# A drain on GpSimd behind the last chunk of the context, in a gated cross-attention with a mixture of experts

## What was changed

One line is added to GpSimd's program in slot 378, between the wait for its last split and the constants of the tail. By its name, a drain lets the engine finish what it has been given before its program goes on. All other engines' programs are the same.

```diff
                 if g == NT * B - 6:
 
                     pool.wait_ge(ctx_split, NC * B)
+                    pool.drain()
                     pool.memset(zero_rows, 0.0).then_inc(tail_consts, 1)
                     pool.memset(ones_wide, 1.0).then_inc(tail_consts, 1)
                     pool.iota(tile_no_i, pattern=[[1, 1]], base=0, channel_multiplier=1).then_inc(tail_consts, 1)
```

## What the kernel has to compute

```python
x = x + tanh(g_xattn[0]) * xattn(layernorm(x), ctx)      # x: 32x100x256, ctx: 32x1444x256
    # Q = q Wq.T + bq; K = ctx Wk.T + bk; V = ctx Wv.T + bv     (16 heads of 16)
    # softmax(Q K.T / 4) V, then Wo and bo
x = x + tanh(g_ffn[0]) * ffn(layernorm(x))
    # probs = softmax(x Wr + br); top 3 of 12 experts, ew = softmax of the top values
    # out += mask_e * w_e * (relu(x w1[e] + b1[e]) w2[e] + b2[e]),  256 -> 640 -> 256
    #        w_e: mean of ew over the rows that chose expert e
    # phi = sigmoid(relu(mean over rows(out) Wp1 + bp1) Wp2 + bp2)
    # out * (1 - 0.8 * (phi > 0.7))
```

## Where the time went without the edit

| what | value |
|---|---|
| time, median of 3 runs | 2171.48 us (2168.44 to 2171.71) |
| the profiled execution: time, span | 2175.21 us, 2173.5 us |
| TensorE busy | 2088.7 us (96%) |
| VectorE busy | 1458.1 us (67%) |
| ScalarE busy | 1307.3 us (60%) |
| GpSimd busy | 878.8 us (40%) |
| granted TensorE clock, mean | 0.979 of full speed |

### Profiler output for the unedited kernel

One profiled execution on the slowest core, in us unless ns is written; L12 is line 12 of the kernel. 1 busy time (PEld: TensorE's weight loads), 2 busy tenths in 40 slices (PEclk: granted clock), 3 DMA queues, 4 the chain that ended last, 5 costly groups with the idle time before them and its releaser, 6 DMA issues. The chain is left out here.

```text
span 2173.5 us, 63929 instructions
## 1 busy us (share of the span) xinstructions
PE 2088.7 (96%) x24158; PEld 1851.8 (85%) x24158; DVE 1458.1 (67%) x3319; ACT 1307.3 (60%) x3073; POOL 878.8 (40%) x1283
## 2 busy tenths in 40 slices
PE   6999999999999999999999999999998499999995
PEld 5788888888888888888888888888887399999994
DVE  5777777777777777777777777777775333333333
ACT  2466666666666666666666666666665377777771
POOL 5434444444444444444444444444431133343331
PEclk9999999999999999999999999999999799999997
DMA  6555555555555555555555555555547644333334
GB/s 169 149 139 139 139 138 144 136 141 134 135 139 146 141 136 138 136 137 141 141 142 140 139 136 145 140 137 138 136 127 254 198 116 114 61 61 59 60 56 136
DMA packets 215087, 288.53 MB, mean 133 GB/s; under 512 B 83416, under 2 KB 146748, under 8 KB 214524
## 3 DMA queue, kind: packets, MB, share of 16 engines
q1 hardware_dynamic: 176684, 208.02, 35.5%
q0 software_dynamic: 31184, 68.44, 14.1%
q10 hardware_dynamic: 6912, 7.99, 1.3%
HBM read 100.74 MB, written 41.29 MB: 65 GB/s over the span
## 5 line engine op out<-in xcount | busy, mean ns | idle before, releaser
L689 DVE TENSOR_REDUCE max_part<-max_ps 100x1 f32<-100x512 f32 x1508 | 972.7, 654 | 349.0 <-PE max_ps L999 322.8
L556 ACT ACTIVATE probs<-score_ps 128x400 f32<-128x400 f32 x1498 | 735.5, 503 | 410.4 <-PE score_ps L982 400.1
L982 PE MATMUL score_ps<-q_stack,k_stack 97*128 97x200 f32 (+1 forms) x2996 | 598.7, 282 | 2.8 <-DVE max_part L689 1.2
L999 PE MATMUL max_ps<-k_stack,q_stack 96*100 96x512 f32 x1508 | 584.9, 388 | 1.3 <-DVE max_part L689 1.0
L982 PEld LDWEIGHTS score_ps<-q_stack,k_stack 97*128 97x128 f32 (+1 forms) x2996 | 463.5, 183 | 68.2 <-issue 30.3
L477 POOL TENSOR_TENSOR ctx_hi<-ctx_raw,zero_col 128x256 fp32r<-128x256 f32 (+1 forms) x384 | 213.3, 586 | 616.6 <-PE v_ps L1013 603.9
L1052 PE MATMUL pv_ps<-probs,v_ones 128*17 128x100 f32 x12288 | 304.8, 250 | 5.8 <-ACT pv_out L571 3.4
L1052 PEld LDWEIGHTS pv_ps<-probs,v_ones 128*17 128x17 f32 x12288 | 257.4, 98 | 51.9 <-issue 37.0
L482 POOL TENSOR_TENSOR ctx_lo<-ctx_raw,ctx_hi 128x256 fp32r<-128x256 f32 (+1 forms) x384 | 258.9, 705 | 7.5
L999 PEld LDWEIGHTS max_ps<-k_stack,q_stack 96*100 96x100 f32 x1508 | 252.6, 168 | 8.2 <-DVE max_part L689 4.1
L614 ACT ACTIVATE k_hl<-k_ps,bk_c 128x512 fp32r<-128x512 f32 (+1 forms) x192 | 127.2, 662 | 208.7 <-PE k_ps L1030 189.4
(11 more groups left out here) (203 smaller groups left out, 2633.2 us busy)
## 6 DMA issues: line engine op xcount, KB each, us to landing
k_stack<-k_hl SPq DMA_DIRECT2D x496, 128.0 KB, 2.6
ctx_raw<-in_ctxT POOLq DMA_DIRECT2D x63, 512.0 KB
k_stack<-k_hl SPq DMA_DIRECT2D x496, 64.0 KB, 2.5
k_stack<-k_hl SPq DMA_DIRECT2D x252, 105.0 KB
w_all<-in_w SPq DMA_DIRECT2D x24, 640.0 KB, 8.8
ctx_raw<-in_ctxT POOLq DMA_DIRECT2D x32, 420.0 KB
k_stack<-k_hl SPq DMA_DIRECT2D x252, 52.5 KB
x_t<-rows_by_expert SPq DMA_DIRECT2D x86, 134.5 KB
```

The source lines that it names most:

```text
L556: act.activation(probs[0:tw, n % PROBS, :], score_bank(n)[0:tw, 0:UH * SQ], ACT.Exp, scale=SCALE).then_inc(exp_done, 1)
L689: dve.tensor_reduce(max_part[b % 2][:, h, j:j + 1], max_bank(m)[0:SQ, 0:CW[j]], AX.X, ALU.max).then_inc(max_read, 1)
L982: ins = pe.matmul(score_bank(n)[0:TW[i], 2 * SQ * p:2 * SQ * (p + 1)], k_stack[b % 2][:, 2 * u + p, 128 * i:128 * i + TW[i]], q_stack[b % ...
L999: pe.matmul(max_bank(m)[0:SQ, 0:CW[j]], q_stack[b % 3][0:96, h // 2, SQ * (h % 2):SQ * (h % 2) + SQ], k_stack[b % 2][0:96, h // 2, k0[j]:k ...
```

## A guess before measuring

TensorE was taken to set the pace where the drain stands; 0.1 to 1 us more on GpSimd would fit in 17 us of idle time, adding 0 us at the end: likeliest 2171.5 us, range 2167 to 2176 us.

## Timing with the edit

The kernel needs nearly the same time, 0.21% less.

The median fell from 2171.56 us to 2166.14 us over 22 runs of each, by 5.4 us. The ratio of the change to before is 0.9979, with a 95% interval of 0.9973 to 0.9985; it is the ratio of the means, without one run of before that took 4057.79 us. The ratio stands for a gain of 4.6 us, its interval for 3.3 to 5.9 us (0.0015 and 0.0027 of 2171.56 us).

A forecast was written before the change was run, and what follows sets the result against it.

The forecast's parts named there:

- TensorE sets the pace where the drain stands: Between 1600 and 1650 us: TensorE is busy 49.95 of 50 us at a granted clock of 1.00, GpSimd 9.85 us.
- GpSimd has idle time for it: Behind the tail memsets, ending at 1613.54 us: GpSimd idles 16.98 us; ScalarE needs them only 31 us after they are done.
- the drain finds the engine empty and takes 0.1 to 1 us: Before the first tail memset: GpSimd's last subtraction is over at 1612.85 us; drain estimated from memsets of 0.13 to 0.32 us.
- The sum: Whole program: 0.1 to 1 us more on GpSimd, 17 us of idle time to take it, 0 us at the end.
- the change removes and moves nothing: GpSimd's program: only one instruction is added, between the wait for the last split and the first tail memset.
- The rival: At the added drain: waiting for outstanding DMAs lasts say 40 us, delaying ScalarE 9 us, about 2180 us; slower by over 0.2%: 0.08.

## Afterwards

### Why the prediction was wrong

**That TensorE sets the pace where the drain stands, and that GpSimd has idle time for it: right.** TensorE is busy 49.96 of 50 us there after as before, and the memsets come 3.4 us later behind the split without anybody waiting for them.

**That the drain finds the engine empty and takes 0.1 to 1 us: wrong.** It took 3.33 us, with GpSimd's last subtraction already done. No row of the timeline of before priced a drain, but the same profile held one: GpSimd's own at the end of the attention stage took 4.32 us, and the first operation behind it had 6.59 us of idle time charged to that line. The sum took its price from memsets of 0.13 to 0.32 us, which stand next to the drain and, as it turned out, say nothing of its length.

**That the change removes and moves nothing, so that the sum is 0 us at the end: this is the step that failed.** It followed the drain forward to the next waits and found room, but did not ask what the later drain of the same engine would have left to do. The added drain shortens the one at the end of the attention stage, which all engines pass before the experts, from 4.32 us to 1.03 us. There GpSimd arrives last (its drain begins at 1729.7 us before, 2.5 us behind that of the next to last engine), all other engines wait for it, and the experts start when its drain ends. That is 3.29 us on the path, and it is the main cause of the measured gain of 4.6 us (interval 3.3 to 5.9 us).

The runs show it by moving the drain. In each trace the stretch from GpSimd's last scatter to the first operation of the experts is shorter than before by what the drains in it are shorter, to within 0.2 us:

| kernel | last drain, us | last scatter to experts, us | ratio to before (interval) |
|---|---|---|---|
| before | 4.32 | 7.58 | |
| drain near the start, behind 6 of GpSimd's 191 DMAs | 3.81 | 7.08 | 1.0007 (0.9996 to 1.0018) |
| drain in the middle, behind 84 | 3.08 | 6.36 | 0.9996 (0.9985 to 1.0008) |
| the change, behind 179 | 1.03 | 4.28 | 0.9979 (0.9973 to 0.9985) |
| the change, second set of runs | 1.03 | 4.28 | 0.9986 (0.9974 to 0.9998) |
| drain in a later idle stretch, behind 185 | 0.54 | 3.83 | 0.9977 (0.9966 to 0.9987) |
| drain directly in front of the last drain | 0.04, and 4.32 for the added one | 7.48 | 0.9995 (0.9986 to 1.0004) |
| no drain, the memsets some 20 us later | 4.32 | 7.59 | 1.0001 (0.9989 to 1.0013) |

The Trainium skill, on the page "VectorE: DVE Perf Modes", section "The DRAIN you can't avoid", says that besides the drain behind each VectorE operation a profile shows drains of about 12 ns, on all five engines, that come with a program's start and end. Of a drain at the end of a stage inside a program it does not speak there. In the trace of before, the drains at the end of the attention stage took 7 ns on SyncE and 17 ns on VectorE, but 419 ns on ScalarE, 1475 ns on TensorE and 4317 ns on GpSimd; for them the measurement decides.

**The rival, that a drain which waits for all that GpSimd's DMA queue has outstanding would last some 40 us and bring about 2180 us: it did not come out.** The drain is longer the more DMAs GpSimd has issued since its last one, but the whole of it was 3.33 us, a fifth of the 16.98 us of idle time behind the memsets.

**What stays open.** The medians differ by 5.4 us in the first set of runs and by 2.8 us in the second. The 3.29 us of the last drain lie inside the second interval (0.4 to 5.6 us) and at the lower edge of the first (3.3 to 5.9 us), so nothing beside it has to be assumed, but up to 2.6 us of something else can't be excluded. The two traces of the change and of before differ by 7.6 us, more than the drain explains. Before, TensorE paused from 1670 to 1672 us and then ran at a granted clock of 0.50 until 1684 us, and at the end, the last result scatter started 2.6 us behind its result before, and 6.7 us after. The trace with the drain directly in front of the last one, whose program is that of before until long behind that point, had no such pause, nor had those with the drain near the start and in the middle, and none of these three kernels gained measurably. So the pause comes and goes without the change; whether the change makes it rarer in the timed runs is not shown.

### What to carry to other kernels

GpSimd's drain at a stage's end has a price, here between 0.04 and 4.32 us, that depends on what the engine did since its last one. Read a drain as an instruction of its own, with a duration and with what arrives last, and ask of the engine that arrives last what it could have finished in earlier idle time. If that is GpSimd, and it issued many DMAs, a drain in an idle stretch shortly before the end can move the wait off the path; here, the later it stood without holding anybody up, the less was left. Where GpSimd does not arrive last, its drain can cost nothing: at the end of this program, before, it took 4.75 us, but was over at 2149.6 us, while SyncE's came at 2173.3 us. A single trace of before can hold a pause that sets the stage back by more than the change is worth, so a difference of a few us in 2170 needs the timed runs and a measure near the suspected spot, such as the 7.58 and 4.28 us here.

### What was not expected of the hardware

GpSimd's drain took 0.04 us with no DMA since the last drain, 0.54 to 0.56 us with 6, 1.03 us with 12, 1.46 us with 84, 3.08 us with 107, 3.33 us with 179, 3.81 us with 185 and 4.32 us with 191. The program waits for the landing of every scatter before the last drain, and the loaded chunks had been used long before, so this is no wait for transfers under way. It isn't proportional to their number: above the 0.04 us, the 12 last scatters cost about 0.08 us each, and the 84 first loads and scatters about 0.02 us each, both worked out from these lengths.

That it is the DMAs, and not all that GpSimd does, was not tried by a run, but one more line of the trace of before speaks for it. It is GpSimd's drain at the program's end:

```profile
L1151 POOLq DRAIN  x1: 4748/4748/4748, 2144.9 to 2144.9; - x1
```

Between the two meetings GpSimd issued 86 scatters and ran 10 other operations, and the drain took 4.75 us. In the attention stage it ran nearly a thousand other operations beside its 191 DMAs, and the drain took 4.32 us. What else the length follows was not tried; loads and scatters were not told apart.

The two drains of a run add up: 3.33 + 1.03, 0.56 + 3.81, 1.46 + 3.08 and 4.32 + 0.04 us make 4.36 to 4.54 us, against 4.32 us for the single one. So little is lost by splitting it, and what was done early is not done again.
